# A Mamba-style mixer kernel: the scores from B and C split in rounded head and rest, stacked in the contraction

## The edit

After `unit`, GpSimd makes `terms` from `bcn`: four copies that round B and C to the matmul's rounded type (F32R) and put each head part in two of three places, and, after these, two subtractions for the rest (value minus head). B is stacked as head, rest, head and C as head, head, rest, so that one contraction over 72 rows (3 terms, 3 heads, 8 states) holds three heads. The steps stand in this order on GpSimd: `terms_of`, then `weighted`. TensorE makes four transposes of 72 columns where it made two of 48, waiting for `terms`, and after them that of `cr`, which now goes to another bank. `scores` is two matmuls in rounded operands, each of its own `bt`. On ScalarE `unit_c` now comes ahead of `masked`, and `bt` is copied for two groups at once. `bcn`, `sq`, `cr` and `crt` have one buffer instead of two. Semaphores are renamed in a few places outside (left out below).

```diff
--- before.py
+++ after.py
@@ -39,6 +39,7 @@
 NS = 8
 SEQ = H * B
 EP = H * 2 * NS
+HS = H * NS // 2
 ROWS = 4
 STEPS = 15
 PAD = L - 1
...
@@ -516,8 +517,8 @@
 
 
     with sp.phase() as ctx:
-        def sb(name, shape):
-            return sp.sb(ctx, "mx_" + name, shape)
+        def sb(name, shape, dt=F32):
+            return sp.sb(ctx, "mx_" + name, shape, dt)
 
         def sem(name):
             return sp.sem("mx_" + name)
...
@@ -531,7 +532,7 @@
         dskip = sb("dskip", [L, H])
         block_mask = sb("block_mask", [EP, DI])
         step_mask = sb("step_mask", [EP, EP])
-        head_col = sb("head_col", [H * NS, H])
+        head_mask = sb("head_mask", [3 * HS, 3])
         spread = sb("spread", [SEQ, 2, EP])
         image_mask = sb("image_mask", [SEQ, B])
         half = sb("half", [L, 2 * H])
...
@@ -564,16 +565,17 @@
         u = sb("u", [L, 2, DI])
         ud = sb("ud", [L, 2, DI])
         sg = sb("sg", [L, 4, DI])
-        sq = sb("sq", [L, 2, EP])
+        sq = sb("sq", [L, EP])
         rs = sb("rs", [L, 2, 2 * H])
         rn = sb("rn", [L, 2, 2 * H])
-        bcn = sb("bcn", [L, 2, EP])
+        bcn = sb("bcn", [L, EP])
         br = sb("br", [L, 2, EP])
-        cr = sb("cr", [L, 2, EP])
+        cr = sb("cr", [L, EP])
         tb = sb("tb", [EP, 2, EP])
-        bt = sb("bt", [H * NS, L])
-        cm = sb("cm", [H * NS, H, L])
-        crt = sb("crt", [EP, 2, L])
+        terms = sb("terms", [L, 2, 2, 3, HS], F32R)
+        bt = sb("bt", [3 * HS, 2, L], F32R)
+        cm = sb("cm", [3 * HS, 2, 3, L], F32R)
+        crt = sb("crt", [EP, L])
         m = sb("m", [L, H, L])
         gyt = sb("gyt", [128, 3, L])
         x2 = sb("x2", [L, 2, D])
...
@@ -582,7 +584,7 @@
         b_v, b_gate, b_bc, b_u, b_s0, b_s1, b_y, b_st = bank
         b_s = (b_s0, b_s1)
 
-        s_const, s_w, s_mem, s_par = sem("const"), sem("w"), sem("mem"), sem("par")
+        s_const, s_mem, s_par = sem("const"), sem("mem"), sem("par")
         s_xt = [sem("xt0"), sem("xt1")]
         s_xin = [sem("xin0"), sem("xin1")]
         s_store = [sem("store0"), sem("store1")]
...
@@ -595,7 +597,7 @@
         s_ct, s_coef, s_pr, s_pm, s_phi = sem("coef_t"), sem("coef"), sem("phi_rhs"), sem("phi_mm"), sem("phi")
         names = ("vmm", "gmm", "vtaken", "halo_in", "halo_out", "conv", "silu", "bcmm", "ut", "sq", "u", "gate",
                  "rs", "rn", "bcn", "br", "cr", "tb", "tr", "cm", "crt", "smm", "m", "ymm", "stmm", "st",
-                 "ud", "gsum", "gy", "gyt_mm", "gyt", "omm", "x2", "rlink")
+                 "terms", "crt_mm", "ud", "gsum", "gy", "gyt_mm", "gyt", "omm", "x2", "rlink")
         e = {n: sem(n) for n in names}
 
         def tile(buf, k_c, k_b):
...
@@ -722,23 +724,41 @@
                     eng.wait_ge(e["bcn"], done(k - 2))
                     settle(eng, sp.settled)
                     eng.tensor_scalar(rs[:, p, :], rs[:, p, :], L2_EPS, None, ALU.add).then_inc(e["rlink"], 1)
-                    eng.wait_ge(e["rlink"], done(k))
+                    eng.wait_ge(e["rlink"], done(2 * k))
                     settle(eng, sp.settled)
                     eng.tensor_tensor(rn[:, p, :], rs[:, p, :], half[:, :], ALU.pow).then_inc(e["rn"], 1)
 
+                def terms_of(ci, b, p, i):
+
+                    k = ci * B + b
+                    eng.wait_ge(e["bcn"], done(k))
+                    eng.wait_ge(e["tr"], done(k - 1))
+                    settle(eng, sp.settled)
+                    for v, heads in enumerate((slice(0, 3, 2), slice(0, 2))):
+                        src = bcn[:, H * NS * v:H * NS * (v + 1)].rearrange("t (g n) -> t g n", g=2)
+                        for g in range(2):
+                            ins = eng.tensor_copy(terms[:, v, g, heads, :], src[:, g, :].unsqueeze(1).to_broadcast([L, 2, HS]))
+                    ins.then_inc(e["rlink"], 1)
+                    eng.wait_ge(e["rlink"], done(2 * k + 1))
+                    settle(eng, sp.settled)
+                    for v, n in enumerate((1, 2)):
+                        src = bcn[:, H * NS * v:H * NS * (v + 1)].rearrange("t (g n) -> t g n", g=2)
+                        ins = eng.tensor_tensor(terms[:, v, :, n, :], src, terms[:, v, :, 0, :].bitcast(F32), ALU.subtract)
+                    ins.then_inc(e["terms"], 1)
+
                 def weighted(ci, b, p, i):
 
                     k = ci * B + b
                     eng.wait_ge(e["bcn"], done(k))
                     eng.wait_ge(s_coef, ci + 1)
-                    eng.wait_ge(e["tr"], done(k - 2))
+                    eng.wait_ge(e["crt_mm"], done(k - 1))
                     eng.wait_ge(e["stmm"], done(k - 2))
                     settle(eng, sp.settled)
-                    for dst, off, q0, name in ((cr, H * NS, 0, "cr"), (br, 0, 2, "br")):
-                        src = bcn[:, p, off:off + H * NS].rearrange("t (h n) -> t h n", h=H)
+                    for dst, off, q0, name in ((cr[:, :], H * NS, 0, "cr"), (br[:, p, :], 0, 2, "br")):
+                        src = bcn[:, off:off + H * NS].rearrange("t (h n) -> t h n", h=H)
                         for j in range(2):
                             w = coef[:, bass.ds(ci % 2, 1), q0 + j, :].rearrange("t o (h b) -> t (o h) b", h=H)[:, :, bass.ds(b, 1)]
-                            ins = eng.tensor_tensor(dst[:, p, :].rearrange("t (h j n) -> t h j n", h=H, j=2)[:, :, j, :],
+                            ins = eng.tensor_tensor(dst.rearrange("t (h j n) -> t h j n", h=H, j=2)[:, :, j, :],
                                                     src, w.to_broadcast([L, H, NS]), ALU.mult)
                         ins.then_inc(e[name], 1)
 
...
@@ -755,7 +775,7 @@
                 eng.wait_ge(s_prep, 14)
                 settle(eng, sp.settled)
                 local_start(0)
-                mixer_turns(eng, in_order((None, own_rows), (2, step), (2, norms), (2, weighted), (2, skipped), (0, halos), (None, units)),
+                mixer_turns(eng, in_order((None, own_rows), (2, step), (2, norms), (2, terms_of), (2, weighted), (2, skipped), (0, halos), (None, units)),
                             lambda ci: None)
 
             @block.scalar
...
@@ -774,15 +794,17 @@
                     k = ci * B + b
                     eng.wait_ge(e["tr"], done(k))
                     eng.wait_ge(e["smm"], done(k - 1))
-                    eng.activation(bt[:, :], b_bc[0:H * NS, 128:128 + L], ACT.Copy)
-                    for h in range(H):
-                        ins = eng.activation(cm[:, h, :], b_bc[0:H * NS, 128 + L:128 + 2 * L], ACT.Copy, scale=head_col[:, h:h + 1])
+                    eng.activation(bt[:, :, :].rearrange("q g t -> q (g t)"), b_bc[0:3 * HS, 0:2 * L], ACT.Copy)
+                    for g in range(2):
+                        for h in range(3):
+                            ins = eng.activation(cm[:, g, h, :], b_bc[0:3 * HS, (2 + g) * L:(3 + g) * L], ACT.Copy, scale=head_mask[:, h:h + 1])
                     ins.then_inc(e["cm"], 1)
 
                 def unit_c(ci, b, p, i):
                     k = ci * B + b
-                    eng.wait_ge(e["ymm"], done(k - 2))
-                    eng.activation(crt[:, p, :], b_bc[0:EP, 128 + 2 * L:128 + 3 * L], ACT.Copy).then_inc(e["crt"], 1)
+                    eng.wait_ge(e["ymm"], done(k - 1))
+                    eng.wait_ge(e["crt_mm"], done(k))
+                    eng.activation(crt[:, :], b_u[0:EP, DI:DI + L], ACT.Copy).then_inc(e["crt"], 1)
 
                 def values(ci, b, p, i):
                     k = ci * B + b
...
@@ -805,8 +827,8 @@
                 def squares(ci, b, p, i):
                     k = ci * B + b
                     eng.wait_ge(e["bcmm"], done(k))
-                    eng.wait_ge(e["rs"], done(k - 2))
-                    eng.activation(sq[:, p, :], b_bc[0:L, 0:EP], ACT.Square).then_inc(e["sq"], 1)
+                    eng.wait_ge(e["rs"], done(k - 1))
+                    eng.activation(sq[:, :], b_bc[0:L, 0:EP], ACT.Square).then_inc(e["sq"], 1)
 
                 def inputs(ci, b, p, i):
                     k = ci * B + b
...
@@ -845,7 +867,7 @@
                     eng.activation(phi[:, bass.ds(ci % 2, 1), :, :].rearrange("q o j b -> q (o j) b"),
                                    b_s1[0:EP, 0:2 * B].rearrange("q (j b) -> q j b", j=2), ACT.Copy).then_inc(s_phi, 1)
 
-                mixer_turns(eng, in_order((2, squares), (2, inputs), (1, silu), (2, masked), (2, unit_c), (0, values),
+                mixer_turns(eng, in_order((2, squares), (2, inputs), (1, silu), (2, unit_c), (2, masked), (0, values),
                                           (3, gated), (None, kernel_rows), (0, gates), (4, store)), boundary)
                 for p in range(2):
                     eng.wait_ge(s_store[p], AHEAD + 16 * (NT // 2))
...
@@ -1000,14 +1022,14 @@
                     k = ci * B + b
                     eng.wait_ge(e["sq"], done(k))
                     eng.wait_ge(e["rn"], done(k - 2))
```

(45 more changed lines are left out.)

## The computation

```python
bc = (v @ w_bc).reshape(Bsz, T, N_HEADS, 2, D_STATE)      # 6 heads, B and C, 8 states
Bm = _l2norm(bc[..., 0, :])
Cm = _l2norm(bc[..., 1, :])
...
def step(carry, inp):
    z, xs = carry
    Bt, Ct, At, dtt, St, ut = inp
    ...
    bu = Bt[..., :, None] * ut[..., None, :]
    z = s * (z - d * a * xs + d * bu)
    xs = xs + d * z
    y = jnp.einsum('bhn,bhnp->bhp', Ct, xs)
    return ((z, xs), y)
```

## Where the time went without the edit

| | |
|---|---|
| three runs | 3707.77 us median, 3702.65 to 3719.6 |
| the profiled execution's own time | 3712.76 us |
| its span | 3710.6 us, mean granted clock 0.916 |
| 1200 to 1400 us, in the mixer: TensorE busy | 186.01 of 200 us, granted clock 1.00 |
| the same stretch: VectorE, GpSimd, ScalarE busy | 155.94, 119.97, 85.76 us |

### Its profile

How to read it: one execution, slowest core, us unless ns; L and a number is a source line. 1 busy time by engine, 2 the same in 40 slices (tenths; PEclk the granted TensorE clock), 3 DMA queues, 4 the chain that set the end, 5 groups by cost and what they waited for, 6 DMA issues and landing times. The chain is left out here.

```text
span 3710.6 us, 64851 instructions
## 1 busy us (share of the span) xinstructions
PE 3177.6 (86%) x17496; PEld 2608.8 (70%) x17496; DVE 2179.1 (59%) x6852; ACT 1134.5 (31%) x3219; POOL 1878.4 (51%) x2517
## 2 busy tenths in 40 slices
PE   8966617999999989999977888888289999999998
PEld 7962215767676767676656888888178888888887
DVE  1124477878787878777632666665355555555554
ACT  0003313444443444344324555554111111111111
POOL 1004333666565656566523677766635455535544
PEclk9985657999999999999978999999599999999999
DMA  7655510000010001000012333332334343433333
GB/s 247 240 179 157 150 29 14 25 26 25 23 27 24 25 25 26 23 25 25 25 34 61 83 96 97 92 90 71 85 75 77 61 71 73 74 60 65 65 62 46
DMA packets 215625, 257.97 MB, mean 70 GB/s; under 512 B 44626, under 2 KB 192115, under 8 KB 214323
## 3 DMA queue, kind: packets, MB, share of 16 engines
q1 hardware_dynamic: 114241, 113.95, 11.4%
q0 software_dynamic: 51200, 64.02, 10.3%
q10 hardware_dynamic: 49937, 77.23, 6.0%
HBM read 116.77 MB, written 140.41 MB: 69 GB/s over the span
## 5 line engine op out<-in xcount | busy, mean ns | idle before, releaser
L1728 POOL DMA_INDIRECT out_rows<-ex_ans,ex_token x256 | 398.9, 1558 | 497.2 <-DVE ex_ans L1820 386.0
L1774 ACT ACTIVATE ex_sil<-ex_bank 128x512 f32<-128x512 f32 x256 | 153.3, 599 | 871.1 <-PE ex_bank L1847 871.1
L1859 PE MATMUL ex_bank<-ex_w,ex_ht 128*128 128x192 f32 x2048 | 342.9, 326 | 0.0
L1859 PEld LDWEIGHTS ex_bank<-ex_w,ex_ht 128*128 128x128 f32 x2048 | 336.0, 190 | 4.9
L1793 DVE TENSOR_TENSOR ex_ht<-ex_sil,ex_bank 128x512 f32<-128x512 f32 x256 | 174.4, 684 | 205.6 <-ACT ex_sil L1774 205.6
L727 POOL TENSOR_TENSOR mx_rn<-mx_rs,mx_half 120x12 f32<-120x12 f32 x112 | 283.3, 2530 | 21.2 <-POOL mx_rs L724 21.2
L992 DVE SCALAR_TENSOR_TENSOR mx_cv<-mx_vb,mx_cw,mx_cv 128x120 f32<-128x120 f32 x1008 | 290.5, 340 | 0.9
L1362 POOL DMA_INDIRECT slots<-ff_z,ff_sidx x224 | 227.8, 1017 | 100.1 <-issue 87.1
L1575 PE MATMUL ff_bank<-ff_w,ff_gt 128*120 128x192 f32 x1344 | 246.7, 348 | 0.0
L1575 PEld LDWEIGHTS ff_bank<-ff_w,ff_gt 128*120 128x120 f32 x1344 | 241.6, 199 | 0.0
L1847 PE MATMUL ex_bank<-ex_zt_low_rest,ex_w_head 128*128 128x512 f32 x512 | 208.1, 406 | 7.5 <-issue 7.5
(11 more groups left out here) (250 smaller groups left out, 7680.2 us busy)
## 6 DMA issues: line engine op xcount, KB each, us to landing
slots<-tk_empty ACTq DMA_DIRECT2D x8, 4224.0 KB, 14.0
ex_z<-slots SPq DMA_DIRECT2D x64, 528.0 KB, 4.3
nm_h<-h_rows SPq DMA_DIRECT2D x28, 360.0 KB, 4.2
x_rows<-nm_x ACTq DMA_DIRECT2D x28, 360.0 KB, 4.8
x_t<-nm_xts ACTq DMA_DIRECT2D x28, 360.0 KB, 5.2
mx_xts<-x_t SPq DMA_DIRECT2D x112, 90.0 KB, 2.4
mx_xin<-x_rows SPq DMA_DIRECT2D x112, 90.0 KB, 1.9
x_rows<-mx_x ACTq DMA_DIRECT2D x112, 90.0 KB, 1.8
```

The lines of the kernel that those rows point to most:

```text
L1728: eng.indirect_dma_start(out=out[:, :], out_offset=IndirectOffsetOnAxis(ap=token[:, p, j:j + 1], axis=0), in_=ans[:, p, j, :], in_offset=N ...
L1774: eng.activation(sil[:, f % 2, :], bank[2 + 2 * (f % 2)][:, :], ACT.Silu).then_inc(e["silu"], 1)
L1859: ins = eng.matmul(o, ht[:, p, f, 128 * j:128 * j + 128], w2[:, px, f, :], start=(f == 0), stop=(f == NH - 1))
```

## A guess before measuring

The prediction took TensorE, nearly full, and a second loop over GpSimd without slack in late turns as bounds; about 1.55 us lost per tile times 112 tiles gave 174 us, 3708 + 174 = 3882, predicted 3880 us, between 3770 and 3960.

## Timing with the edit

New time over old: 1.0305, so slower.

The changed kernel takes 3827.0 us (median of 4 runs, 3820.15 to 3834.74) against 3713.68 us for the kernel before, run beside it: ratio 1.0305, 95% interval 1.028 to 1.033, so 113 us slower. The forecast was 3880 us, 172 us slower.

What follows compares the result with a forecast made beforehand.

Steps and rivals of the forecast that it cites:

- TensorE nearly full, the loop over GpSimd close behind it: Mixer: TensorE busy 186 of 200 us early; B/C loop through GpSimd, transposes and ScalarE to next project nearly as long.
- Two single passes give back 0.9 us a turn, less 0.2: TensorE score matmuls: two single passes replace four of 491 ns per tile, saving about 0.9 us, less 0.2 for transposes.
- GpSimd adds 2.1 us between `bcn` and cr: GpSimd, second loop: four copies about 0.3 us each, two subtractions 0.3 to 0.4, dependent step 0.2; together about 2.1 us.
- Slack of 1.2 us in early turns and none in late ones, 1.55 us lost on average: Wait from cr ready to its transpose: 1.2 us early, none late; loss +1.0 early, about +2.1 late, average about 1.55.
- ScalarE adds 0.1 us: ScalarE in the second loop: the wider bt copy adds 0.1 us.
- Since cr comes after the terms, its transpose is late: TensorE's transpose of cr: comes 2.1 us later than its operands allowed before, because cr follows terms.
- The way to the other side, GpSimd's copies cheap and the time at 3641 us: Mixer: loop keeps slack, TensorE's net 0.7 us comes through in most turns; 67 us less, 3641 us; faster given 0.08.

## Afterwards

### Why the forecast had the direction right and the size too large

The main cause of the 113 us: six instructions on GpSimd, four rounding copies and two subtractions, were put into the loop that runs from one tile's normed B and C over GpSimd, TensorE's transposes and ScalarE's copies to the next turn's first TensorE stage. That loop was almost as long as TensorE's own work. With these six left out and all else of the change kept, the kernel took 3657.8 us; with them, 3827.0: 169 us. The shorter score matmuls are real, but are only waited away: rounded against fp32 they gave 50 us with the terms constant, and 1 us with the terms made on GpSimd. The forecast was 3880 us, 172 more than before; the path was right, its terms too large.

- **TensorE nearly full, the loop over GpSimd close behind it.** Right. Before, TensorE was idle 11.6 us ahead of its transposes from 625 to 1880 us, in late turns, until 0.1 us after cr was written; after, 120.9 us, ended by the terms. The means over 80 tiles show where the 1.2 us a turn went: `bcn` to cr's transpose 2.42 to 3.32 us, cr's transpose to the next `project` 3.19 to 3.54, all before `bcn` unchanged.
- **Two single passes give back 0.9 us a turn, less 0.2.** Right in TensorE's terms (the group went from 1.47 to 0.57 us). With the terms constant it came through as 50 us in all, 0.45 us a tile: the first four turns of a chunk gained 0.84 us each, the last eight nothing. There TensorE waited for VectorE's `m`, 42.4 us in all with rounded scores and 3.9 us with fp32 ones.
- **GpSimd adds 2.1 us between `bcn` and cr.** The terms do take that (0.99 + 0.19 + 0.92 us in an early turn, 2.3 us on average over 80 tiles), but the delay of cr's end was 1.66 us (3.22 less 1.56). This term of the sum was mis-sized, since it left out that cr's own pair of instructions gets shorter at its new place, from 521 to 277 ns each. With the terms left out, or put behind cr, cr's instructions stood right behind `bcn` again and took 495 and 516 ns.
- **Slack of 1.2 us in early turns and none in late ones, 1.55 us lost on average.** The slack was read from two turns, and to cr's own transpose, ahead of which TensorE makes two of `bcn`: the first of the three stood 1.0 us behind cr in the early turn. Over 80 tiles cr's transpose stood 0.86 us behind cr on average before (2.42 less 1.56) and 0.10 after, so about 0.8 us of the 1.66 were hidden and 0.9 paid (`bcn` to cr's transpose, 2.42 to 3.32). The forecast put the loss at 1.0 us in early turns and 2.1 in late ones; it was 0.63 us in the first eight turns of a chunk (11.40 to 12.03) and 1.8 in the last eight (12.33 to 14.14). The loss over these tiles was 1.22 us a turn (11.87 to 13.09), so the sum was too large by a quarter there. Multiplying by all 112 tiles was a second slip: the last 15 turns, which have no kernel rows to build beside the tile, lost 0.36 us each (11.29 to 11.65).
- **ScalarE adds 0.1 us.** The step from cr's transpose to `project` grew by 0.2 us in the median (2.96 to 3.16) and by 0.35 in the mean. The rest is what the forecast did not have: stretches at half of TensorE's clock, 95.6 us from 625 to 1880 us against 27.3 before, nearly all of them in the last eight turns of a chunk, where TensorE waits most. The four matmuls of the gates right after such a wait took 2.76 us instead of 1.46. Filling the wait with four matmuls whose result nobody uses cut these stretches to 37.5 us, the mean of the step from 3.54 to 3.39 us at the same median, and the time by 13 us, though the two intervals overlap. Where this costs anything, it brought the result nearer to the forecast, which did not have it.
- **Since cr comes after the terms, its transpose is late.** True of this kernel, but not the reason for the loss. With cr ahead of the terms on both engines the kernel took 3853.5 us, no faster: ScalarE's masked copies then wait for the terms, and they stand ahead of the values and the gated output, on which the next turn's first stage waits.
- **The way to the other side, GpSimd's copies cheap and the time at 3641 us.** It did not happen: the copies cost 363 ns each, where about 0.3 us was estimated, and 288 ns behind cr. With nothing made on GpSimd at all the kernel took 3657.8 us; the 0.6 us a turn that this way counted on came through as 0.5.

### What to carry to other kernels

Before work is moved off a full engine onto another, measure how far behind it the second-longest loop of the pipeline runs, over all turns and not one: that slack, and not the time saved, is what the change may spend. A matmul in rounded operands in three terms has to have its heads and rests made by someone; where that engine stands in a loop with little slack, what exceeds the slack is paid and the gain is waited away. Here 0.9 of the 1.66 us a tile were paid, and of a gain of 50 us 1 us was left. Two cheap runs tell this apart: the preparation left constant, and the matmul put back alone.

### What the runs showed of the hardware

- GpSimd's small operations depend on what stands beside them. The same multiplication of 48 columns took 521 ns directly behind `bcn`, while VectorE runs the convolution, and 277 ns 2.3 us later; the rounding copies took 363 ns in the first place and 288 ns in the second, the subtractions 425 and 311 ns. Of the 214 before, from 625 to 1880 us, the 135 that overlap most with the convolution's steps (two inputs in SBUF) took 667 ns on average, up to 1117; the 77 that overlap most with `mx_ud<-mx_bank,mx_ud`, which has one of its two inputs in a PSUM bank, took 272 ns. After the change the rounding copies took 617 ns beside the first and 219 ns beside the second. That VectorE is the cause is read from this overlap; no run took VectorE's work away. The Trainium skill, page "SBUF — State Buffer", section "Who interferes with whom", says that a VectorE instruction with two inputs in SBUF contends with a GpSimd instruction that reads SBUF; the convolution's steps are of that kind, and the times here agree.
- The granted clock was at full or at half in every stretch of the traces, 2.4 or 1.2 GHz. After the change there were 21 stretches at half clock from 625 to 1880 us; in the 14 us ahead of 14 of them, about a turn, no single wait of TensorE was longer than 1.8 us, and ahead of the others the longest was 3.2 us. In one of these turns the four matmuls of the gates took 2.76 instead of 1.46 us. The Trainium skill, page "TensorE: Matmul & The Clock Gate", section "HAM oscillation — how this bites in real kernels", describes matmul groups that start at the low clock after a wait for data, of about 3 to 5 us there. The late turns here show the same start at the low clock, in most cases after shorter waits.
- A score matmul of 360 columns in fp32 is recorded as two passes of about 470 to 491 ns, in rounded operands as one of 374 to 379 ns, at 48 or 72 contracted rows.
